# Eight experts after a decoder's attention: the third layer with its weights stationary and its input scaled by gate weights spread through DRAM

### Which function is being tuned?

```python
def _L0_ffn_ref(x, gate_w, gate_b, w1, b1, w2, b2, w3, b3):
    E, K = 8, 2
    probs = softmax(x @ gate_w.T + gate_b)
    _, topi = top_k(probs, K)
    onehot = one_hot(topi, E)
    cw = einsum('bske,bsk->bse', onehot, probs[..., :K])   # the first K probabilities, put at the chosen experts
    out = zeros(x.shape)
    for e in range(E):
        h = relu(x @ w1[e] + b1[e])
        h = relu(h @ w2[e] + b2[e])
        h = h @ w3[e] + b3[e]
        out = out + cw[..., e:e + 1] * h
    return out
...
x = layernorm(x + ffn(x))
```

### Which lines change?

Layer 3 now has w3 stationary and 400 tokens moving, and sums all experts of a group, b3 times the gate weights included, in one PSUM bank. For that its input is multiplied by the gate weights beforehand, on VectorE. The gate weights stand with tokens on columns then, and must be the same on all 128 partitions: SyncE writes the transposed weights (8 x 400) to DRAM and reads them back with every row on all partitions (128 x 3200, 1,600 KB). The residual is added in the transposed form, four transposes turn the sum back, and ScalarE writes the normalised output. Layer 3 runs one step later than before, h2 has three buffers, and the loop over groups is written out on every engine, with the preparation of group n at fixed steps from prepared_at(n). The core of the diff:

```diff
+NI = NG * E
+def prepared_at(n):
+    return E * (n - 1) - E // 2 if n > 1 else 0
...
+        cw_d = nc.dram_tensor("cw_d", (NG, E, GT), F32).ap()
...
+        cwb = [view(carve(E * GT), E * GT).rearrange("p (e n) -> p e n", e=E) for _ in range(2)]
...
 # SyncE
-            with sp.Fori(0, NG // 2) as gg:
-                for u in range(2):
-                    g = gg * 2 + u
-                    sp.wait_ge(out_ready, g + 1)
...
+            def spread_weights(g):
+                sp.wait_ge(cwT_ready, g + 1)
+                sp.dma_start(cw_d[g], cwT[g % 2][:, :]).then_inc(cw_out, 16)
+                sp.wait_ge(cw_out, 16 * (g + 1))
+                if g >= 2:
+                    sp.wait_ge(h2_scaled, E * (g - 1))
+                sp.dma_start(cwb[g % 2].rearrange("p e n -> p (e n)"),
+                             cw_d[g:g + 1].rearrange("o e n -> o (e n)").broadcast_to([128, E * GT])).then_inc(cwb_in, 16)
+            spread_weights(0)
+            for g in range(NG):
+                if g + 1 < NG:
+                    spread_weights(g + 1)
+                sp.wait_ge(out_ready, g + 1)
+                sp.dma_start(out[g * G:(g + 1) * G].rearrange("b t n -> t b n"), fin[g % 2][:, :, :]
+                             ).then_inc(out_stored[g % 2], 16)
...
 # TensorE
-            def layer3(g, u, e):
-                pe.wait_ge(h2_ready, g * E + e + 1)
-                pe.wait_ge(h3_used, g * E + e - 1 + 2)
-                for b in range(G):
-                    last = nc.tensor.matmul(ps[0:T, 6 + e % 2, b * C:(b + 1) * C], h2[e % 2][:, b * T:(b + 1) * T],
-                                            wexp[2][:, e, :], start=True, stop=True)
-                last.then_inc(h3_posted, 1)
+            def layer3(i):
+                g, e = i // E, i % E
+                y = ps[:, 6 + g % 2, 0:GT]
+                if e == 0:
+                    pe.wait_ge(cwT_ready, g + 1)
+                    if g >= 2:
+                        pe.wait_ge(out_ready, g - 1)
+                    passed(pe)
+                    nc.tensor.matmul(y, b3_s[:, :], cwT[g % 2][:, :], start=True, stop=False)
+                pe.wait_ge(h2_scaled, i + 1)
+                nc.tensor.matmul(y, wexp[2][:, e, :], h2[i % 3][:, :], start=False, stop=(e == E - 1)
+                                 ).then_inc(h3_posted, 1)
+            def tokens_last(g):
+                pe.wait_ge(yT_ready, g + 1)
+                for b in range(G):
+                    last = nc.tensor.transpose(ps[0:T, 6 + g % 2, b * C:(b + 1) * C], yT[g % 2][:, b * T:(b + 1) * T],
+                                               ident[:])
+                last.then_inc(y_posted, 1)
...
+            for i in range(NI + 3):
+                if i < NI:
+                    layer1(i)
+                if 1 <= i <= NI:
+                    layer2(i - 1)
+                if i >= 3:
+                    layer3(i - 3)
+                if i == 1:
+                    weights_first(0)
+                for n in range(1, NG):
+                    at = i - prepared_at(n)
+                    if at == 8:
+                        weights_first(n)
+                for n in range(1, NG):
+                    at = i - prepared_at(n)
+                    if at == 3:
+                        transposed(n)
+                    if at == 5:
+                        logits(n)
+                if i >= E + 4 and i % E == 4:
+                    tokens_last(i // E - 1)
+            tokens_last(NG - 1)
...
 # ScalarE
+            def write_out(g):
+                act.wait_ge(shift3, g + 1)
+                if g >= 2:
+                    act.wait_ge(out_stored[g % 2], 16 * (g // 2))
+                for b in range(G):
+                    last = nc.scalar.activation(fin[g % 2][:, b, :], ps[0:T, 6 + g % 2, b * C:(b + 1) * C], ACT.Identity,
+                                                scale=sm3[:, POST + 48 + b:POST + 49 + b],
+                                                bias=sm3[:, POST + 52 + b:POST + 53 + b])
+                last.then_inc(out_ready, 1)
...     # in step i: relu1(i), relu2(i - 1), ...
+                if i >= E + 7 and i % E == 7:
+                    write_out(i // E - 1)
...
 # VectorE
-                    for b in range(G):
-                        last = V.scalar_tensor_tensor(x2[u][:, b, :], ps[0:T, 6 + e % 2, b * C:(b + 1) * C],
-                                                      cw[u][:, b, e:e + 1], x2[u][:, b, :], ALU.mult, ALU.add)
-                    last.then_inc(h3_used, 1)
...
+            def copy_cwT(g):
+                dve.wait_ge(cwT_posted, g + 1)
...
+                V.tensor_copy(cwT[g % 2][:, :], ps[0:E, 1, 64:64 + GT]).then_inc(cwT_ready, 1)
+            def scale(i):
+                g = i // E
+                dve.wait_ge(h2_ready, i + 1)
+                if i % E == 0:
+                    dve.wait_ge(cwb_in, 16 * (g + 1))
+                V.tensor_tensor(h2[i % 3][:, :], h2[i % 3][:, :], cwb[g % 2][:, i % E, :], ALU.mult).then_inc(h2_scaled, 1)
+            def add_residual(g):
+                dve.wait_ge(h3_posted, E * (g + 1))
+                if g >= 2:
+                    dve.wait_ge(y_posted, g - 1)
+                V.tensor_tensor(yT[g % 2][:, :], ps[:, 6 + g % 2, 0:GT], x2T[g % 3][:, :], ALU.add).then_inc(yT_ready, 1)
...
+            for i in range(NI + 2):
+                for n in range(1, NG):
...
+                    if i - prepared_at(n) == 9:
+                        copy_cwT(n)
+                if i == 1:
+                    copy_cwT(0)
+                if i >= 2:
+                    scale(i - 2)
...
+                if i >= E + 3 and i % E == 3:
+                    add_residual(i // E - 1)
+                if i >= E + 5 and i % E == 5:
+                    last_stats(i // E - 1)
+                if i >= E + 6 and i % E == 6:
+                    last_shift(i // E - 1)
+            add_residual(NG - 1)
+            last_stats(NG - 1)
+            last_shift(NG - 1)
```

More of the change, by code:

```diff
@@ L282, in build @@
                            for k in (C, C, E, E))
-        x2T, h1, h2 = ([view(carve(GT), GT) for _ in range(2)] for _ in range(3))
+        x2T, h2 = ([view(carve(GT), GT) for _ in range(3)] for _ in range(2))
+        h1, yT = ([view(carve(GT), GT) for _ in range(2)] for _ in range(2))
         cwT = [view(carve(GT), GT, rows=E) for _ in range(2)]
@@ L377, in build @@
         cwT_ready = sem("cwT_ready")
-        base_posted = sem("base_posted")
+        cw_out = sem("cw_out")
+        cwb_in = sem("cwb_in")
         h1_posted = sem("h1_posted")
@@ L383, in build @@
         h3_posted = sem("h3_posted")
-        h3_used = sem("h3_used")
+        h2_scaled = sem("h2_scaled")
+        yT_ready = sem("yT_ready")
+        y_posted = sem("y_posted")
+        shift3 = sem("shift3")
         out_stored = [sem(f"out_stored{i}") for i in range(2)]
@@ L489, in _ @@
                                  v_d[bass.ds(b, 1)].rearrange("o p n -> (o p) n")).then_inc(g_in, 16)
-            with sp.Fori(0, NG // 2) as gg:
-                for u in range(2):
-                    g = gg * 2 + u
-                    sp.wait_ge(out_ready, g + 1)
-                    passed(sp)
-                    sp.dma_start(out[bass.ds(g * G, G)].rearrange("b t n -> t b n"), fin[u][:, :, :]
-                                 ).then_inc(out_stored[u], 16)
+            def spread_weights(g):
[13 more added lines that the diff above has]
+                             ).then_inc(out_stored[g % 2], 16)
             for u in range(2):
-                sp.wait_ge(out_stored[u], 16 * (NG // 2 + 1))
+                sp.wait_ge(out_stored[u], 16 * (NG // 2))
         @block.tensor
@@ L717, in logits, with weights_first @@
                 pe.wait_ge(x2T_ready, g + 1)
+                if g:
+                    pe.wait_ge(cwT_ready, g)
                 for b in range(G):
-                    last = nc.tensor.matmul(ps[0:T, 1, b * E:(b + 1) * E], x2T[u][:, b * T:(b + 1) * T], gw_s[:],
+                    last = nc.tensor.matmul(ps[0:T, 1, b * E:(b + 1) * E], x2T[g % 3][:, b * T:(b + 1) * T], gw_s[:],
                                             start=True, stop=True)
                 last.then_inc(logits_posted, 1)
-            def weighted_bias(g, u, part):
-                if part == 0:
-                    pe.wait_ge(cw_ready, g + 1)
-                    for b in range(G):
-                        last = nc.tensor.transpose(ps[0:E, 0, b * T:(b + 1) * T], cw[u][:, b, :], ident[0:T, 0:T])
-                    last.then_inc(cwT_posted, 1)
-                else:
+            def weights_first(g):
+                pe.wait_ge(cw_ready, g + 1)
+                for b in range(G):
+                    last = nc.tensor.transpose(ps[0:E, 1, 64 + b * T:64 + (b + 1) * T], cw[g % 2][:, b, :], ident[0:T, 0:T])
+                last.then_inc(cwT_posted, 1)
@@ new lines, in layer1, with layer2 @@
+            def layer1(i):
+                if i % E == 0:
+                    pe.wait_ge(x2T_ready, i // E + 1)
```

(261 more changed lines are left out.)

10 lines of the change are left out of this document (5 added, 5 removed).

### Where does the old version spend its time?

How to read it: one execution, slowest core, us unless ns; L and a number is a source line. 1 busy time by engine, 2 the same in 40 slices (tenths; PEclk the granted TensorE clock), 3 DMA queues, 4 the chain that set the end, 5 groups by cost and what they waited for, 6 DMA issues and landing times.

```text
span 1184.6 us, 30580 instructions
## 1 busy us (share of the span) xinstructions
PE 1113.3 (94%) x11511; PEld 575.8 (49%) x11511; DVE 593.4 (50%) x1861; ACT 878.2 (74%) x1333; POOL 102.0 (9%) x157
## 2 busy tenths in 40 slices
PE   7879999938799999999999999999999996999997
PEld 3547666627444444444444444444444442777775
DVE  7999999997512213122131221312213122688886
ACT  4657665631489899899898989989999895555654
POOL 2242455520000000000000000000000000000000
PEclk9999999979899999999999999999999998899999
DMA  4578999940212213122131221212222110000000
GB/s 157 182 274 313 411 392 390 359 167 1 55 57 86 81 59 106 55 84 80 59 106 55 85 79 61 103 55 87 77 63 101 55 55 2 1 15 7 7 14 15
DMA packets 32174, 130.58 MB, mean 110 GB/s; under 512 B 4369, under 2 KB 11517, under 8 KB 32125
## 3 DMA queue, kind: packets, MB, share of 16 engines
q1 hardware_dynamic: 32124, 129.98, 30.9%
HBM read 76.36 MB, written 53.61 MB: 110 GB/s over the span
## 4 chain that ended last, share of the span: by engine, by line
PE 74%; DVE 21%; issue 3%; ACT 1%; DMA 0%; DVEq 0%; POOL 0%; SPq 0%; ACTq 0%
PE ps L601 30%; PE ps L615 26%; PE ps L753 5%; DVE ps L1214 4%; PE ps L741 4%; PE ps L746 4%; DVE ps L1207 3%; DVE arena L1205 3%; DVE arena L1195 3%; PE ps L597 1%; DVE arena L1208 1%; DVE arena L1065 1%; PE ps L570 1%; PE ps L734 1%; DVE arena L1093 1%
## 5 line engine op out<-in xcount | busy, mean ns | idle before, releaser
L923 ACT ACTIVATE arena<-ps 128x400 f32<-128x400 f32 (+4 forms) x864 | 610.2, 761 | 70.0 <-PE ps L601 41.1
L601 PE MATMUL ps<-arena 32*128 32x400 f32 (+1 forms) x3072 | 383.1, 545 | 4.9 <-DVE arena L1344 4.9
L615 PE MATMUL ps<-arena 128*18 128x200 f32 x6144 | 335.8, 336 | 0.2 <-ACT arena L923 0.2
L615 PEld LDWEIGHTS ps<-arena 128*18 128x18 f32 x6144 | 142.1, 96 | 261.7 <-issue 115.1
L1348 DVE COPY arena<-ps 128x400 f32<-128x400 f32 x32 | 18.4, 574 | 381.2 <-PE ps L615 381.2
L601 PEld LDWEIGHTS ps<-arena 32*128 32x128 f32 (+1 forms) x3072 | 127.1, 177 | 135.0 <-ACT arena L923 102.5
L515 PEld LDWEIGHTS ps<-wv_s,arena 128*128 128x128 f32 (+1 forms) x768 | 90.0, 190 | 24.6 <-DMA arena<-ctxT_dram 11.9
L515 PE MATMUL ps<-wv_s,arena 128*128 128x128 f32 (+1 forms) x768 | 98.3, 282 | 3.7 <-DMA arena<-ctxT_dram 3.7
L520 PE MATMUL ps<-arena,wk_s 128*128 128x482 f32 (+1 forms) x192 | 85.1, 578 | 0.0
L1020 POOL TENSOR_TENSOR arena<-arena 128x256 f32<-128x256 f32 x100 | 72.7, 727 | 129.2 <-DVE arena L1205 128.5
L1551 DVE SCALAR_TENSOR_TENSOR arena<-ps,arena 100x128 f32<-100x128 f32 x256 | 71.7, 342 | 23.0 <-PE ps L753 21.0
(11 more groups left out here) (162 smaller groups left out, 940.4 us busy)
## 6 DMA issues: line engine op xcount, KB each, us to landing
arena<-v_d SPq DMA_DIRECT2D x30, 864.0 KB, 4.5
arena<-ctxT_dram SPq DMA_DIRECT2D x32, 722.0 KB, 8.6
arena<-k_d SPq DMA_DIRECT2D x30, 722.0 KB, 4.1
v_d<-arena SPq DMA_DIRECT2D x22, 864.0 KB, 9.9
k_d<-arena SPq DMA_DIRECT2D x22, 722.0 KB, 11.4
v_d<-x_all SPq DMA_DIRECT2D x10, 864.0 KB, 11.7
k_d<-x_all SPq DMA_DIRECT2D x10, 722.0 KB, 12.5
out_dram<-arena SPq DMA_DIRECT2D x8, 200.0 KB
```

Source lines behind the costliest of these rows:

```text
L601: return nc.tensor.matmul(ps[0:m, bank, 0:4 * T], kT[u][lo:lo + 32, t * 128:t * 128 + m], qbd[u][lo:lo + 32, :, :], start=True, stop=True)
L615: last = nc.tensor.matmul(ps[32 * j:32 * j + 2 * VW, ACC, un * 200:un * 200 + 200], vst[u][0:m, t, c:c + 2 * VW], pexp[t % 3][0:m, o:o + 200],
L923: nc.scalar.activation(pexp[t % 3][0:m, 4 * T * lo:4 * T * hi].rearrange("p (a n) -> p a n", a=hi - lo), ps[0:m, bank:bank + hi - lo, 0:4 ...
```

### How long did it take before?

| | before |
|---|---|
| time, median of 3 runs | 1186.55 us (1186.33 to 1186.76) |
| the profiled execution's own time | 1186.35 us |
| its span | 1184.6 us |
| PE busy in the span | 1113.3 us (94%) |
| DVE busy | 593.4 us (50%) |
| ACT busy | 878.2 us (74%) |
| layer 1, L741, matmuls | 55.2 us, x128 |
| layer 2, L746, matmuls | 55.5 us, x128 |
| layer 3, L753, matmuls | 65.5 us, x512 |
| weighted sum on VectorE, L1551 | 71.7 us, x256 |
| mean granted TensorE clock | 0.974 |

### Did it help?

Run time went up by 2.0%.

| | before | after |
|---|---|---|
| time, median | 1186.65 us (4 runs) | 1210.83 us (4 runs) |
| ratio to before, 95% interval | | 1.0201 [1.0183, 1.0219] |
| the profiled execution's span | 1184.6 us | 1209.1 us |
| PE busy | 1113.3 us (94%) | 1112.3 us (92%) |
| DVE busy | 593.4 us | 549.4 us |

What follows compares the result with a forecast made beforehand. The prediction took TensorE to bound the expert stage, busy 20.88 of 20.90 us per group. Terms: -13 (third layer) + 11 (group 0) + 4 (group 1) + 9 (groups 2 to 7) + 1 (tail) = +12 us: 1198 us, range 1184 to 1212.

Steps and rivals of the forecast that it cites:

- The third layer gives back 0.20 us an expert, 12.8 us: Expert stage on TensorE: third layer falls from 0.87 to 0.67 us for each of 64 experts, giving back 12.8 us.
- the tail: End of the kernel: an add, transposes and ScalarE's writes are added, costing 1 us.
- Write, read and scaling take some 9.5 us: Each group's DRAM trip before its first third-layer product: spread copy about 6.7 us; write, read and scaling some 9.5 us.
- Groups 0 and 1 lose 15 us: First two groups' trips: group 0 idles 8 us, perhaps 3 more at 0.50 clock; group 1 waits 4 us.
- SyncE starts the trip only behind the output's wait; I put 1.5 us on each of groups 2 to 7, 9 us: Groups 2 to 7: trip starts after the wait for the output two groups back, about 8 us before use; 9 us lost.
- After an idle stretch it ran at half its clock: TensorE in group 0: after idling it runs at 0.50 of its clock, costing perhaps 3 us more.
- The other side: DRAM trip takes about 5 us, later groups never wait, the first loses only 5 us: 1180 us; chance of faster 0.19.

### Why the prediction missed

The forecast was 1198 us, 12 us slower; measured were 24 us slower, 1210.83 us against 1186.65 us. The direction was right, the size about half. The main cause of the outcome: SyncE starts each group's trip through DRAM only after it has waited for the output of a group that ended shortly before, and that output depends on the trip before. From group 1 on this makes a loop of 22.7 to 24.1 us from the first scaling of one group to that of the next, while TensorE has only 19.3 us of work at the full clock. With that one order changed (from group 2 on, the weights sent ahead of the wait for the output two groups back) and every transfer kept, the kernel took 1189.16 us, 1.0011 of before, in place of 1.0201.

- "The third layer gives back 0.20 us an expert, 12.8 us": right in its mechanism, a little large in sum. Layer 3 follows at 0.67 us and not 0.87. A group free of waits takes 19.5 us where it took 20.9, 1.4 us for each of eight groups, 11 us. With the trips made but nobody waiting for them (and other numbers in the gate weights' place) the kernel measured 0.9923 of before, 9 us, where the forecast had 12 for the product and the tail together. The tail alone was not measured.
- "Write, read and scaling take some 9.5 us": right. In a late group the write was issued at 1132.92 us and the product started at 1142.19, 9.3 us. The Trainium skill (SBUF — State Buffer, "The DMA setup-cost knee") fits a transfer by 2 us and its bytes over 436 GB/s; by that the read of 1,638,400 bytes would be an estimated 5.8 us. The trace has more, 6.1 to 7.4 us, median 6.3, and it is the trace that counts.
- "Groups 0 and 1 lose 15 us": the right thing, somewhat large. Between the kernel with the early start and the one without waits lie 10 us by the ratios (7 to 14 by their intervals). TensorE stood still for the scaled input for 5.65 us in group 0, where 8 us were forecast, and for 2.12 us in group 1, where 4 were.
- "SyncE starts the trip only behind the output's wait; I put 1.5 us on each of groups 2 to 7, 9 us": this step failed. The place was right and the size was not. Those groups cost 22 us by the ratios (19 to 26); the six lengths from the scaling of group 1 to that of group 7 (23.12, 24.09, 23.14, 22.72, 22.79 and 22.77 us), each compared with 19.5, give 21.6 us. What the term left out stands behind the wait in VectorE's queue. In the changed kernel the scaling that waited began at 1141.56 us, and the next group's top two only at 1143.74 and its gate weights at 1146.66, for which TensorE waited again. In the group that ran at the full clock this second wait was 1.77 us; together with the parts of the direct waits inside that group's 22.72 us (0.63 and 1.02 us) it is the whole difference to the 19.30 us of work.
- The share of VectorE's queue can be read at the full clock. With the late start kept, and the next group's top two and gate weights made ahead of the waiting scaling, a group took 21.0 to 21.1 us. That is 1.5 to 1.6 us above 19.5, about what was forecast for the direct wait; the other 1.6 to 1.7 us of the changed kernel's 22.72 were the queue behind the wait. In the time of the whole kernel little of it came back: it still took 1206.77 us, 1.0167 of before, 4 us less (0 to 8 by the intervals). A part of the reason is that two of the groups fell to a granted 0.92 and took 22.7 and 22.8 us.
- "After an idle stretch it ran at half its clock" was applied to group 0 alone. In the changed kernel the window of group 0 shows a granted 0.87, and of the six from group 1 on five show 0.93 and one 1.00. In those six the clock cost nothing of its own: take the time of the read in it from each, and 16.66 to 16.68 us are left in all of them. That fits slower products running while VectorE's chain was waited for anyway. The clock did cost once that chain was out of the way: with the gate weights made ahead of the waiting scaling, groups took 21.0 to 21.1 us at 1.00 and 22.7 at 0.92.
- Moving the preparation two steps earlier, so that the gate weights and TensorE's transpose of them stood directly behind the waiting scaling, made it 1.0391. TensorE then stopped one step sooner, for 5.0 to 5.4 us in groups 2 to 6, and the granted clock there was 0.80 to 0.89; the shares of the two were not separated.
- "The other side", faster transfers and 1180 us: nothing of the kind. The transfers were not fast, and it was an order of issues that took the gain away.

Of the two parts of the loss that the runs separate, some 22 us are the late start and 10 us the exposed trips of groups 0 and 1; 9 us of gain stand against them. The forecast had the gain 3 us too large and groups 0 and 1 5 us too large; these nearly cancel, and what is left is the late start, 13 us too small. Within the late start, wait, VectorE's queue and clock do not add up: with the early start and VectorE's order left as it was, no group from 2 on waited for the transfer. Whether the first two trips could be hidden was not tried.

### What carries over to other kernels?

When a change puts a round trip into a software pipeline, write down for every engine that issues or waits what stands ahead of it and behind it in its fixed order, and follow the chain round once: if the trip waits for something that needs the last trip, the period is the loop's length and not the busiest engine's work, and a gain in that engine's work is worth nothing. A wait in an in-order queue is to be priced with everything behind it. The cure may be as small here as which of two waits one queue takes first: 1210.83 us became 1189.16 us.

### What did the runs show that was not expected?

- A write of 12.5 KB right behind the 200 KB output's store in the same queue lets the read go 2.49 us after its issue (1132.92 to 1135.41); with no store ahead of it, 1.38 us (1055.27 to 1056.65 in the kernel with the early start, whose eight trips all took 1.37 to 1.42 us there). So the store's place in the order cost each trip of groups 2 to 7 another 1.1 us. The Trainium skill (SBUF — State Buffer, "The DMA setup-cost knee") has a roughly fixed 2 us for a small transfer; this one, from issue to the issue that waited for it, took less.
- Waits of about the same length in TensorE were followed by products at half speed in some groups and not in others. Behind a wait of 1.65 us the layer 3 product at 1142.19 is recorded at 1.70 us where it is 0.94 in the group before, and the window from 1142 to 1144 us shows a granted 0.50, the lower of the two levels, 1.2 GHz. Behind the longer wait of 2.07 us that ended at 1119.47 the stretch to 1122 shows 1.00. Why the one and not the other stays open:

```profile
1142.00:1144.00 2.00, 1.81 (x3) 1.15 (x4) 1.83 (x12) 1.20 (x3) 0.00 (x0) 0.50 0.00 0
1119.40:1122.00 2.60, 2.53 (x8) 1.41 (x8) 2.39 (x20) 1.92 (x5) 0.00 (x0) 1.00 0.04 9
```

  The Trainium skill (TensorE: Matmul & The Clock Gate, "HAM oscillation — how this bites in real kernels") tells of a kernel that waits some 3 to 5 us for a transfer in each turn and so runs a part of each turn at the lower level. The waits here are shorter. The windows of this kernel from group 1 to group 6 show the same pattern in five groups; one group with such a wait kept the full clock.
